# Routing two token tiles at a time, and moving the expert bias work, in an attention and mixture-of-experts layer

### What does this kernel compute?

```python
x = x + ga * attention(layernorm(x) * (1 + ca) + sa)
h = layernorm(x) * (1 + cb) + sb
logits = h @ router_w + router_b                     # 8 experts
topk_vals, topk_idx = jax.lax.top_k(logits, 2)
topk_w = jax.nn.softmax(topk_vals, axis=-1)
expert_out = silu(h @ expert_w[e] + expert_b[e])     # for the chosen e
out = sum(topk_w * expert_out) @ proj_w + proj_b
x = x + gb * rmsnorm(h + out)
```

### What does the change do?

`choose` and `place` work on two tiles with one set of instructions, with broadcast operands where a per-partition scalar served before, and each pair's ranks and ids are made together. `expert_biases` is split: the bias halves are made by VectorE in the attention (iteration 29), ScalarE copies them to `ebc` behind the last modulation, and the one-hot rows (`expert_rows`) and the offsets come behind the evictions of four blocks. `ebc` and `oneh` have 16 rows, not 128, and GpSimd's memsets of them are gone. The bias tiles lie where h2 tiles lay, so h2 tile 7 takes the place of tile 0, and its modulation waits for the first logits and the spills of tiles 0 to 5.

```diff
-    ebc = at("ebc", [128, D], BF16, 92 * KB)
+    ebc = at("ebc", [16, D], BF16, 92 * KB)
-    oneh = at("oneh", [128, NBK, 128], BF16, 193 * KB)
+    oneh = at("oneh", [16, NBK, 128], BF16, 193 * KB)
...
-        return h2[:, (tc + 2) % 8, :, :]
+        return h2[:, (2, 3, 4, 5, 6, 1, 0, 2)[tc], :, :]
...
-            g.memset(ebc[:, :], 0.0).then_inc(s_ebz, 1)
-            g.wait_ge(s_u2, 8)
-            g.memset(oneh[:, :, :], 0.0).then_inc(s_ebz, 1)
...
-                    if tc > 2 and i == 0:
-                        rank_tile(tc - 3)
+                    if tc in (4, 6) and i == 0:
+                        rank_pair(tc // 2 - 2)
                     if tc > 1 and i == 2:
                         route_tile(tc - 2)
-                    if tc > 2 and i == 3:
-                        row_ids(tc - 3)
+                    if tc in (4, 6) and i == 3:
+                        row_ids(tc // 2 - 2)
             turn_group(6, 3)
-            rank_tile(5)
+            rank_pair(2)
             for grp in range(4):
                 turn_group(7, grp)
             route_tile(6)
-            row_ids(5)
-            rank_tile(6)
+            row_ids(2)
             route_tile(7)
-            row_ids(6)
-            rank_tile(7)
-            pe.wait_ge(s_pr, 8)
+            rank_pair(3)
+            pe.wait_ge(s_pr, 4)
             pe.matmul(P[2][:, 128:136], ones_bf[:, :], cumb[:, 7, :], start=True, stop=True).then_inc(s_rk, 1)
-            row_ids(7)
+            row_ids(3)
...
                 then(v.reduce_max(largest, lg, AX))
-                then(v.scalar_tensor_tensor(lsc[:, :], lg, largest, ridx[:, 0, :], ALU.is_equal, ALU.mult))
-                then(v.reduce_max(lmx[:, :], lsc[:, :], AX))
-                then(v.tensor_scalar(onehot, lsc[:, :], lmx[:, 0:1], None, ALU.is_equal))
+                then(v.tensor_tensor(lsc[:, :, :], lg, wide(largest, E), ALU.is_equal))
+                then(v.tensor_mul(lsc[:, :, :], lsc[:, :, :], ridx[:, 0:2, :]))
+                then(v.reduce_max(lmx[:, :], lsc[:, :, :], AX))
+                then(v.tensor_tensor(onehot, lsc[:, :, :], wide(lmx[:, :], E), ALU.is_equal))
...
+                v.tensor_tensor(aeq[:, :, :], iota[:, 0:64].unsqueeze(1).to_broadcast([128, 4, 64]),
+                                arf[:, 0, :].unsqueeze(2).to_broadcast([128, 4, 64]), ALU.is_equal)
+                then(v.tensor_tensor(rsel[:, :, :], iota[:, :].unsqueeze(1).to_broadcast([128, 4, 128]),
+                                     arf[:, 1, :].unsqueeze(2).to_broadcast([128, 4, 128]), ALU.is_equal))
+                v.tensor_scalar_mul(asel[:, 0, :, :], aeq[:, :, :], pcol[:, 0:1])
                 for i in range(2):
-                    v.tensor_scalar(rsel[:, t % 2, i, :], iota[:, :], arf[:, 1, i:i + 1], None, ALU.is_equal)
-                    v.tensor_scalar(asel[:, t % 2, i, 0, :], iota[:, 0:64], arf[:, 0, i:i + 1], pcol[:, 0:1],
-                                    ALU.is_equal, ALU.mult)
-                    ins = v.tensor_scalar(asel[:, t % 2, i, 1, :], iota[:, 0:64], arf[:, 0, i:i + 1],
-                                          float(128 * t), ALU.is_equal, ALU.mult)
+                    ins = v.tensor_scalar_mul(asel[:, 1, 2 * i:2 * i + 2, :], aeq[:, 2 * i:2 * i + 2, :],
+                                              float(128 * (t + i)))
                 ins.then_inc(s_ro, 1)
...
+                if n == 29:
+                    expert_biases()
...
-                    if tc >= 3 and i == 0:
-                        place(tc - 3)
-                    if tc >= 2 and i == 2:
-                        choose(tc - 2)
+                    if tc in (4, 6) and i == 0:
+                        place(tc // 2 - 2)
+                    if tc in (3, 5, 7) and i == 2:
+                        choose(tc // 2 - 1)
...
-            place(5)
-            choose(6)
-            place(6)
-            choose(7)
-            place(7)
+            place(2)
+            choose(3)
+            place(3)
             first_blocks()
             further_blocks()
-            ring_offsets()
-            expert_biases()
-            v.tensor_sub(msc[:, 3, :], msc[:, 0, :], msc[:, 1, :]).then_inc(s_d12, 1)
-
             for b in range(NBK):
+                if b == 4:
+                    ring_offsets()
+                    expert_rows()
+                    v.tensor_sub(msc[:, 3, :], msc[:, 0, :], msc[:, 1, :]).then_inc(s_d12, 1)
...
+                if tc == 7:
+                    a.wait_ge(s_lg, 1)
+                    a.wait_ge(s_hs[0], 96)
                 for grp in range(4):
                     a.wait_ge(s_tp2, 4 * tc + grp + 1)
...
+            a.wait_ge(s_om, 32)
+            a.wait_ge(s_ebl, 33)
+            a.copy(ebc[:, :], ebp[:, :]).then_inc(s_ebc, 1)
```

More of the change, by code:

```diff
@@ L149, in build_program @@
     cring = at("cring", [1, NCH, NOV], F32, 83 * KB + 32)
-    rsel = at("rsel", [128, 2, 2, 128], BF16, 80 * KB)
-    asel = at("asel", [128, 2, 2, 2, 64], BF16, 84 * KB)
+    rsel = at("rsel", [128, 4, 128], BF16, 80 * KB)
+    asel = at("asel", [128, 2, 4, 64], BF16, 84 * KB)
+    aeq = at("aeq", [128, 4, 64], BF16, 184 * KB)
+    posx = at("posx", [128, 3, 2, E], F32, 184 * KB + 512)
+    logits = at("logits", [128, 2, 2, E], F32, 184 * KB + 704)
+    lsc = at("lsc", [128, 2, E], F32, 184 * KB + 832)
+    ebl = at("ebl", [16, D], BF16, 164 * KB)
+    ebh = at("ebh", [16, D], BF16, 168 * KB)
+    ebf = at("ebf", [16, D], F32, 172 * KB)
+    ebp = at("ebp", [16, D], BF16, 180 * KB)
     wos = [at("wo0", [128, 8, D], BF16, 32 * KB), at("wo1", [128, 8, D], BF16, 85 * KB)]
@@ L160, in build_program @@
     xt = at("xt", [128, NBK, DC, 128], BF16, 0)
-    ebc = at("ebc", [128, D], BF16, 92 * KB)
-    ebf = at("ebf", [16, D], F32, 96 * KB)
+    ebc = at("ebc", [16, D], BF16, 92 * KB)
     eos = at("eos", [128, NBK, 2 * EC], BF16, 96 * KB)
@@ L166, in build_program @@
     stg = at("stg", [128, NSTG, D], BF16, 168 * KB)
-    ebh = at("ebh", [16, D], BF16, 88 * KB)
-    ebl = at("ebl", [16, D], BF16, 84 * KB)
     slf = at("slf", [1, 2, NCH, NOV], F32, 60 * KB)
@@ L217, in build_program @@
     rwb = nc.alloc_sbuf_tensor("rwb", [128, DC, E], BF16)
-    logits = nc.alloc_sbuf_tensor("logits", [128, 2, E], F32)
-    lsc = nc.alloc_sbuf_tensor("lsc", [128, E], F32)
-    lmx = nc.alloc_sbuf_tensor("lmx", [128, 1], F32)
+    lmx = nc.alloc_sbuf_tensor("lmx", [128, 2], F32)
     msc = nc.alloc_sbuf_tensor("msc", [128, 6, 8], F32)
@@ L227, in build_program @@
     pm = nc.alloc_sbuf_tensor("pm", [16, 4], F32)
-    posx = nc.alloc_sbuf_tensor("posx", [128, 3, E], F32)
     posf = nc.alloc_sbuf_tensor("posf", [128, 8, 2], F32)
-    posi = nc.alloc_sbuf_tensor("posi", [128, 2], I32)
-    ari = nc.alloc_sbuf_tensor("ari", [128, 2, 2], I32)
-    arf = nc.alloc_sbuf_tensor("arf", [128, 2, 2], F32)
+    posi = nc.alloc_sbuf_tensor("posi", [128, 2, 2], I32)
+    ari = nc.alloc_sbuf_tensor("ari", [128, 2, 4], I32)
+    arf = nc.alloc_sbuf_tensor("arf", [128, 2, 4], F32)
     idf = nc.alloc_sbuf_tensor("idf", [128, 64], F32)
@@ L375, in build_program @@
         s_rk = sem("s_rk")
-        s_pos = sem("s_pos")
         s_us = [sem(f"s_us{i}") for i in range(4)]
@@ L384, in build_program @@
         s_ebl = sem("s_ebl")
-        s_ebz = sem("s_ebz")
+        s_ebc = sem("s_ebc")
         s_eb = sem("s_eb")
@@ L444, in _ @@
                 load_group(0, lo // 4, hi // 4, s_kv0[part])
+            for r in range(2):
+                sp.dma_start(out=ebf[8 * r:8 * r + 8, :], in_=expert_b[:, :]).then_inc(s_ebl, 16)
             for k in range(96):
@@ L499, in _ @@
             store_rows(7)
-            for r in range(2):
-                sp.dma_start(out=ebf[8 * r:8 * r + 8, :], in_=expert_b[:, :]).then_inc(s_ebl, 16)
             spill_h2(6)
@@ L674, in _ @@
             g.wait_ge(s_hs[0], 96)
+            g.wait_ge(s_ebc, 1)
             g.wait_ge(s_gi, 1)
@@ L824, in route_tile @@
                 pe.wait_ge(s_h2, 4 * (n + 1))
-                if n > 0:
-                    pe.wait_ge(s_mk, n)
-                    pe.wait_ge(s_pr, n)
+                if n >= 2:
+                    pe.wait_ge(s_mk, n // 2)
+                    pe.wait_ge(s_pr, n // 2)
                 for dc in range(DC):
@@ L831, in route_tile, with rank_pair, row_ids @@
                 ins.then_inc(s_lg, 1)
[L833 to L841, removed]
+            def rank_pair(p):
+                pe.wait_ge(s_mk, p + 1)
+                if p > 0:
+                    pe.wait_ge(s_pr, p)
+                for n in (2 * p, 2 * p + 1):
+                    col = P[2][:, 64 + 8 * n:64 + 8 * n + 8]
+                    ins = pe.matmul(col, before[:, :], mkb[:, n, :], start=True, stop=(n == 0))
+                    if n > 0:
+                        ins = pe.matmul(col, ones_bf[:, :], cumb[:, n - 1, :], start=False, stop=True)
                 ins.then_inc(s_rk, 1)
-            def row_ids(n):
-                pe.wait_ge(s_ro, n + 1)
-                for i in range(2):
+            def row_ids(p):
```

(81 more changed lines are left out.)

### What does the profiler show before the change?

The page is one execution under the profiler, slowest core; times in us unless marked ns, Lnnn a source line. Parts: engine busy times, 40 slices in busy tenths (PEclk is TensorE's granted clock), DMA queues, the critical chain, the costliest instruction groups (busy, mean ns, idle before and its releaser), DMA issues.

```text
span 2102.2 us, 46952 instructions; the slowest of 8 cores (2073.0 to 2102.2 us)
## 1 busy us (share of the span) xinstructions
PE 1784.7 (85%) x17646; PEld 1195.1 (57%) x17846; DVE 945.8 (45%) x1790; ACT 956.3 (45%) x1554; POOL 199.5 (9%) x390
## 2 busy tenths in 40 slices
PE   1388999999998999999999799973688989896896
PEld 0244455444445666666666464432587979796443
DVE  3166221344324655655622114788843333333465
ACT  0123121222316998988898693333922222221232
POOL 1010100000000000000000100012211111110210
PEclk9999999999999999999999999995899999998898
DMA  9989935776537799898658993557979989997754
GB/s 189 171 213 230 202 81 101 156 155 143 97 91 202 227 247 221 235 231 215 206 104 113 68 175 116 170 173 196 190 136 196 198 181 198 203 198 237 250 182 156
DMA packets 120892, 370.81 MB, mean 176 GB/s; under 512 B 14928, under 2 KB 54864, under 8 KB 101840
## 3 DMA queue, kind: packets, MB, share of 16 engines
q0 software_dynamic: 45568, 163.10, 45.4%
q1 hardware_dynamic: 68320, 170.87, 26.1%
q10 hardware_dynamic: 6784, 33.82, 4.2%
HBM read 430.95 MB, written 87.83 MB: 247 GB/s over the span
## 4 chain that ended last, share of the span: by engine, by line
PE 69%; DMA 13%; DVE 7%; issue 6%; ACT 4%; POOL 0%; DVEq 0%; ACTq 0%; SPq 0%; POOLq 0%
PE ps L874 12%; PE p L794 10%; PE ps L913 10%; PE ps L784 10%; PE ps L916 8%; DMA eo<-eos 5%; PE p L759 5%; DMA wm_bf<-wmod 3%; PE ps L1021 3%; PE p L1077 3%; PE ps L1077 2%; ACT xt L1623 2%; DMA wv<-wv_t 2%; ACT pt L1601 1%; DMA xin<-xb 1%
## 5 line engine op out<-in xcount | busy, mean ns | idle before, releaser
L1601 ACT ACTIVATE pt<-ps,bias_g 128x1024 bf16<-128x1024 f32 x512 | 552.9, 1113 | 72.3 <-PE ps L784 68.5
L794 PEld LDWEIGHTS p<-vg,pt 128*128 128x128 bf16 x4096 | 272.9, 98 | 145.4 <-issue 39.9
L794 PE MATMUL p<-vg,pt 128*128 128x129 bf16 x4096 | 319.1, 220 | 21.7 <-issue 12.2
L784 PE MATMUL ps<-qu,kg 128*128 128x512 bf16 x917 | 283.5, 381 | 17.8 <-ACT pt L1601 6.3
L874 PE MATMUL ps<-wc,xt 128*128 128x128 bf16 x3840 | 240.5, 222 | 37.8 <-ACT eos L1657 14.9
L1483 DVE COPY wc<-wr 128x2048 bf16 x240 | 163.9, 694 | 236.1 <-PE ps L877 221.7
L874 PEld LDWEIGHTS ps<-wc,xt 128*128 128x128 bf16 x3840 | 231.3, 100 | 41.6 <-issue 41.3
L1657 ACT ACTIVATE eos<-ps 128x128 bf16<-128x128 f32 x368 | 100.5, 280 | 307.7 <-PE ps L877 274.7
L913 PE MATMUL ps<-hring,wk 128*128 128x512 bf16 x713 | 176.0, 387 | 3.7 <-ACT kst L1575 2.0
L916 PE MATMUL ps<-wv,hring 128*128 128x512 bf16 x749 | 170.2, 379 | 3.1 <-ACT vst L1582 1.6
L759 PE MATMUL p<-hown,wq 128*128 128x512 bf16 x507 | 163.5, 380 | 2.3 <-DVE qmx L1138 2.0
(11 more groups left out here) (261 smaller groups left out, 1980.4 us busy)
## 6 DMA issues: line engine op xcount, KB each, us to landing
wmf<-wmod SPq DMA_DIRECT2D x64, 1024.0 KB, 7.4
wr<-expert_w POOLq DMA_DIRECT2D x80, 512.0 KB, 14.1
xin<-xb SPq DMA_DIRECT2D x32, 1024.0 KB, 11.4
wbs<-expert_w POOLq DMA_DIRECT2D x48, 512.0 KB, 7.3
wr<-wbs POOLq DMA_DIRECT2D x48, 512.0 KB, 14.6
wm_bf<-wmod POOLq DMA_DIRECT2D x32, 512.0 KB, 14.0
eo<-eos SPq DMA_DIRECT2D x40, 256.0 KB, 15.5
vs<-vst ACTq DMA_DIRECT2D x16, 528.0 KB, 8.6
```

Of the source, the lines that this page charges most:

```text
L784: ins = pe.matmul(PS[:, u % 2 * 2 + i, :], kgs[gg % 2][:, kc * 128:(kc + 1) * 128], qu[:, n % 8, :], start=True, stop=True)
L794: ins = pe.matmul(P[qs // 2][:, qs % 2 * 129:qs % 2 * 129 + 129], pt[:, u % 3, i * 512 + qs * 128:i * 512 + (qs + 1) * 128], vgs[gg % 2][: ...
L1601: a.activation(pt[:, u % 3, :], PS[:, u % 2 * 2:(u % 2 + 1) * 2, :], AF.Exp, bias=bias_g[:, gg % 2:gg % 2 + 1], scale=float(1.0 / np.sqrt( ...
```

### What were the times without the change?

| what | value |
|---|---|
| time, median of 3 runs (lowest to highest) | 2114.18 us (2101.31 to 2332.26) |
| profiled execution, its own time | 2103.71 us |
| its span on the slowest core, core 0 | 2102.2 us |
| busy: TensorE / VectorE / ScalarE / GpSimd | 85% / 45% / 45% / 9% |
| chain that ended last: PE / DMA / DVE / issue / ACT | 69% / 13% / 7% / 6% / 4% |
| output projection's matmuls (L1021), busy | 115.3 us |
| store of 528 KB `vs<-vst`, issue to landing | 8.6 us |
| store of 256 KB `eo<-eos`, issue to landing | 15.5 us |

### What was predicted before the run?

Around the change no engine was taken as saturated; the chain of waits ran through VectorE. Gains of 7 + 1 + 8 = 16 us off an undisturbed 2108 us gave 2092 us, range 2073 to 2113.

### What happened to the run time?

Run time went up by 0.57%.

The change made the kernel slower: 2115.67 us (median of 20 runs) beside 2105.22 us for the kernel before (also 20), a ratio of 1.0057 with a 95% interval of 1.0045 to 1.0069. The profiled execution after took 2111.20 us, with a span of 2109.6 us on core 5; all eight spans lie between 2099.9 and 2109.6 us, where those of before went from 2073.0 to 2102.2. A few executions of both kernels, such as the one of 2332.26 us before, ran in a slower state of the chip and are not in the ratio.

What follows compares the result with a forecast made beforehand.

Steps and rivals of the forecast that it cites:

- the 16-row product costs TensorE the same: Expert bias product: reading 16 rows in place of 128 was claimed to cost TensorE the same, with no term in the sum.
- Projection: Output projection: pairs need half as many tiny VectorE operations, so the stage falls to TensorE's pace, 7 us in all.
- Pairing of the last two tiles against the wait of tile 7's modulation for the store of h2 tiles: After the projection: one round for tiles 6 and 7 saves 5 us, modulation waiting for the spill costs 4.4, net 1.
- Bias work out of the way of the first evictions: Before TensorE's first eviction: about 12 us go, 4 count as lost behind four blocks, net 8; bias halves fit the attention.
- The expert loop simply starts earlier.: Expert loop behind the bias work: mostly TensorE's, claimed only to start earlier, with no further term in the 16 us sum.
- The way to the other side: Spill lands 17 us after issue (tail loses 8 us), offsets stall evictions, broadcasts slow VectorE: 2120 us; slower by over 2%: 4%.

### Why was the prediction wrong?

The main cause of the slowdown is the expert bias product over 16 rows in place of 128. It sits behind every 16 full matmuls, 368 times, and lengthens each block from 0.95 to 1.157 us, by 0.207 us. The 360 blocks from the first further one on thus need 74 us more of TensorE; about 42 us of that went into waits that TensorE had before, and the loop grew from 397.8 to 418.5 us. For the 11 us between (74 less 42 less 20.7) the traces show one part: the granted clock over the loop was 0.98 before and 1.00 after, by an estimate 8 us (2% of 398). The rest is open, and neither part was tried alone. Putting 16 rows into the old kernel, and nothing else, made it 1.27% slower (0.95% to 1.59%); putting 128 rows back into the changed kernel made it 0.66% faster than the old one (0.48% to 0.84%). The two ratios, 1.0127 and 0.9934, multiply to 1.0060, and the whole change measured 1.0057, so within their intervals nothing else is left to explain.

The step of the prediction that failed is the sentence that the 16-row product costs TensorE the same, which left a term of 74 us of TensorE's work out of the sum. It took the product's own length, and that is right: 0.22 us before, 0.23 after. What it missed is what the product does to its neighbours. In the trace the loads of weights around a 16-row product no longer start ahead of their matmuls, and the full-size matmuls wait on both sides of it. With 64 rows the pitch was the same as with 16 (1.16 us), with 96 nearly that of 128 (0.96 us), each in one run. The Trainium skill, "TensorEngine Tiling (Array Packing)", section "Tiling Modes", lists arrays of 64 and 32 rows beside the full one and states "Mode switching requires drain"; the traces fit it, with 0.207 us for the pair of changes around one product. That a product of 64 rows or fewer runs in such a mode, and that it is the switch that drains the array, is inferred and not shown; the runs show the cost, its place and that its threshold lies between 64 and 96 rows.

The other steps, one by one:

- Projection. The prediction had VectorE's 16.7 us for each tile fall to TensorE's pace, 7 us in all. TensorE took over, at 15.6 to 16.3 us a tile, and the stage went from 135.8 to 130.6 us: 5.1 us, right in kind; the forecast was somewhat too large, because 15.5 us a tile left out that TensorE still waits 0.2 to 0.8 us for the normalized tile each time. The 115.3 us that it divided by eight also cover only 497 recorded matmuls of 512; the page after has all 512, with 117.7 us.
- Pairing of the last two tiles against the wait of tile 7's modulation for the store of h2 tiles: forecast 5 us less against 4.4 us more, net 1. Measured: one round of 8.25 us in place of two that took 14.1 together, 5.8 us less. The modulation of tile 7 began 8.3 us behind the last aggregate in place of 3.4, so 4.9 us later, and the round another 0.7 us later, as a pair needs the logits of both tiles; 0.2 us came in behind it. That store took 8.68 us on the chain, where 8.6 had been assumed. Net 0.0.
- Bias work out of the way of the first evictions: forecast 12 us less and 4 back, net 8. The stage up to the first expert matmul went from 38.7 to 31.0 us, 7.7, with 4.10 us of stall behind four blocks. The bias halves did fit into the attention: the projection's first matmul starts at 1271.6 us on the median core before and 1271.9 after.
- "The expert loop simply starts earlier." The first further block starts 13.2 us earlier on the slowest cores. Of these 2.5 us were there at the start of the projection and come from comparing two different cores; 2.2 of the gain were lost again between the first expert matmul and that block, where eight bias products stand (8 x 0.207 is 1.7 us, an estimate). So the change itself was worth 10.7 us there, not 16. With 128 rows the measured ratio of 0.9934 is 14 us of 2105, beside the 16 that were forecast; that they are so close is in part luck, as 10.7 us are all that the stages before the loop show.
- The way to the other side that the prediction named (a slow store, offsets that stall both evicting engines, slow broadcast operands) did not come about. The kernel became slower by a way that it had ruled out in half a sentence. The pairing, the store and the offsets as causes of the loss are out: the old kernel has none of them and lost 1.27% by the 16 rows alone, and with 128 rows the kernel that has all of them was faster than the old one.

Why only 0.57% slower, when the stretch from the first to the last bias product grew by 31.6 us on the median core (442.4 to 474.0) and began 11.7 us earlier (1471.8 to 1460.1, medians of the first product)? The metric takes the slowest core. Before, the cores ended the loop between 1900.2 and 1929.1 us; after, all between 1929.3 and 1938.3. The cores that ended last had the most waits to give (42 us on the core that ended last, 28 on the one that ended first), so the latest end moved by only 9.2 us.

### What carries over to other kernels?

Between full-size matmuls, try small products at the full contraction size, padded with zeros (96 rows were as good here, 64 were not): cutting the product to 16 or 64 rows saved no time of its own and cost 0.207 us each time it stood among full ones. Look at the pitch of start times over a repeated block, not at the length or mean of one instruction, which changed by 6 ns here. And before counting on idle time in a loop, check what it hides: 42 us of waits absorbed more than half of the 74, and the changed kernel without the product (ratio 0.9965 to the old one) was no faster than with 128 rows (0.9934), with 62 us of waits in its loop.

### What did the runs show of the hardware?

The cost of a short product has a step and no slope. A product of 96 rows behaved as one of 128 (pitch 0.96 and 0.95 us), one of 64 as one of 16 (1.16 us). With the slower blocks TensorE was also granted more clock. From 1560 to 1650 us the granted clock of the kernel before was 0.96 of full speed, with gaps between its matmuls. The row of that window (busy us and instructions of PE, PEld, DVE, ACT, POOL, then clock, DMA share, GB/s), first before:

```profile
1560.00:1650.00 90.00, 77.17 (x1300) 75.65 (x1298) 35.90 (x53) 20.45 (x76) 13.92 (x25) 0.96 0.98 199
```

then after, with no gaps:

```profile
1560.00:1650.00 90.00, 90.00 (x1326) 76.72 (x1324) 33.55 (x50) 21.65 (x78) 18.62 (x32) 1.00 0.90 184
```

TensorE is shown busy for all of 90 us there and did 1326 matmuls, only 2% more than in 77.17 us before. A full busy row was here a sign of the slower block, not of more work.
